# Attention: the product burst of a step cut into two column halves, each ahead of a pair of row-maximum matmuls

## The chip, the cores and the metric

The kernel runs on one core of a Trainium2 chip, as one launch. The metric is the device time of the launch in microseconds (us). The engines named below are TensorE (PE in the rows; PEld is its weight load), VectorE (DVE), ScalarE (ACT), GpSimd (POOL) and SyncE (SP), which issues DMAs. SBUF is the on-chip memory, PSUM the accumulator memory of eight banks into which TensorE writes.

## The reference

Two transformer layers over one sequence of 2048 tokens with 128 features, all in float32. Each layer is a causal attention with 16 heads of 8 dimensions and rotary positions, and a feed-forward part, both with a layer norm ahead and a residual behind. Only the attention is touched. Cut to that, for one layer:

```python
x = x + attention(layernorm(x))          # then x = x + feed_forward(layernorm(x))
# attention, per head: q, k, v of shape [2048, 8]
scores = (q @ k.T) / sqrt(8)             # causal: later keys masked
attn   = softmax(scores)
out    = attn @ v                        # all heads joined, then out @ w_o
```

## The kernel before

**Tiling.** The heads are taken in four groups of four (HG = 4), the queries in four blocks of 512 (BLK), the keys in 16 tiles of 128. A step `s` of a group is one block of queries against one key tile; blocks 0 to 3 need 4, 8, 12 and 16 key tiles, so a group has 40 steps (STEPS), counted through the blocks. In the last four key tiles of a block, only the queries from the tile's own on are computed, so widths go 512, 384, 256, 128.

**What a step is made of.** Exponentials need the row maxima first, so these are found by a separate set of matmuls, 20 steps ahead (LEAD). A step of the loop therefore carries work of two steps:

- *Scores* (line 541), heads 0 to 3, one matmul each, keys by queries. Even heads lie on partitions 0 to 63, odd ones on 64 to 127, so two neighbours can run side by side in the array. ScalarE takes the exponential of each from PSUM into SBUF (line 784). Three banks (TURNING) are used in turn, so a score matmul waits until the exponential three before it is done: score 1 of a step waits for exponential 2 of the step before, score 3 for exponential 0 of the same step.
- *Maxima* (line 512), for step s + 20: queries by keys, in two pairs of heads, each pair in two banks of its own. On the causal diagonal a mask is added by four small matmuls (line 518), and the width is 128, 256, 384 or 512. VectorE reduces a pair at a time (line 675), into `max_parts`. A pair of matmuls waits (`s_read`) until VectorE has read that pair of the step before.
- *Product* (line 554, the function `product`): probabilities of step s - 2 (LAG) times values, four heads in four column strips of the array, accumulated in one bank over all key tiles of a block. It is float32, and the trace shows eight matmul records for four matmuls. Its last matmul signals `pv_done`, for which ScalarE waits before it reuses probability slots (16 of them, four steps) and before it copies a finished block out (line 776). On the diagonal GpSimd masks the probabilities first (line 893).

At the end of blocks come turns of the maxima (line 530) and of the output (line 565), which use the same three banks.

**What sets the order.** Each engine has its own instruction stream, written by loops over the same steps; semaphores join them. In the trace TensorE's matmuls start in the written order. In the function `step` it is: scores 0 and 1, first pair of maxima, product, scores 2 and 3, second pair of maxima. In the last group of a layer, steps 20 to 39 have no maxima left to find; there the output projection and the weight preparation are interleaved. Ahead of step 0 of each layer stand projections of q, k and v, rotary work and the first 20 steps' maxima.

Of the kernel before, what the change touches and what calls it, by code (L numbers as in the profile page):

```python
# [27 lines left out]
P = 128  # L28
T, D = 2048, 128
H, DH = 16, 8  # L30
NT = T // P
BLK = 512
TPB = BLK // P
# [8 lines left out]
VW = 32  # L42
# [7 lines left out]
STEPS = FIRST[NB]  # L50
LEAD = 20
HEAD = STEPS - LEAD
LAG = 2
NSLOT = 16
S_BANKS, E_BANKS, O_BANK, X_BANK = 0, 4, 6, 7
# [4 lines left out]
def block_of(step):  # L60
    return max(b for b in range(NB) if FIRST[b] <= step)
# [27 lines left out]
def build(nc, x_in, w_qkv, w_o0, log_scale, w1, b1, w2, b2, w_q, w_k, w_v, w_o1, w_gate, w_up, w_down, out):  # L89
    ctx = ExitStack()  # L90
    with ctx:
        def sb(name, shape, dt):
            return ctx.enter_context(nc.sbuf_tensor(name, shape, dt))

        def sem(name):
            return ctx.enter_context(nc.semaphore(name))
# [8 lines left out]
        VG = sb("v_group", [P, NT, HG, VW], FP32)  # L105
# [28 lines left out]
        PS = ctx.enter_context(nc.psum_tensor("ps", [P, 8, 512], FP32))  # L134
# [10 lines left out]
        PR = WORK[:, 0:NSLOT * BLK].rearrange("p (s n) -> p s n", s=NSLOT)  # L145
# [206 lines left out]
        def attention(layer):  # L352
# [6 lines left out]
            e_full, e_done, masked = sem(L + "exp_in"), sem(L + "exp_done"), sem(L + "masked")  # L359
            pv_done, o_kept, o_turned = sem(L + "pv_done"), sem(L + "o_kept"), sem(L + "o_turned")  # L360
# [5 lines left out]
            high, mid, low, doubled = sem(L + "high"), sem(L + "mid"), sem(L + "low"), sem(L + "doubled")  # L366
# [40 lines left out]
            def exp_step(s):  # L407

                b = block_of(s)
                kt = s - FIRST[b]  # L410
                return b, kt, P * max(0, kt - TPB * b)

            def beside(g, s, nxt):

                return (g, s + LEAD) if s < HEAD else (nxt, s - HEAD) if nxt is not None else None

            def maxima_ended(g, s, nxt, ago):

                t = s + LEAD - ago
                who, t = (g, t) if t < STEPS else (nxt, t - STEPS)  # L420
                return (who, M_END[t]) if t in M_END and who is not None else None

            def block_ended(g, s, prev, ago):

                t = s - ago
                who, t = (g, t) if t >= 0 else (prev, t + STEPS)
                return (who, M_END[t]) if t in M_END and who is not None else None
# [8 lines left out]
            def wait_for(eng, sem, value):  # L436

                if value > 0:
                    eng.wait_ge(sem, value)

            def heads(g, j):

                return slice(ROWS * (j % 2), ROWS * (j % 2) + ROWS), 2 * g + j // 2
# [9 lines left out]
            def turning_bank(s, kind, n):  # L453
                return TURNING[USES.index((s % STEPS, kind, n)) % len(TURNING)]
# [9 lines left out]
            def bank_free(g, s, kind, n, prev):  # L464

                at = USES.index((s, kind, n)) - len(TURNING)
                while True:
                    if at < 0 and prev is None:
                        return e_done, 0
                    s, kind, n = USES[at % len(USES)]  # L470
                    before = 0 if at >= 0 else -1
                    if kind == "exp":
                        return e_done, g * (4 * STEPS) + (before * 4 * STEPS + 4 * s + n + 1)
                    if kind == "max":
                        ahead = 1 if s >= HEAD + M_TURN else 0
                        if g + before + ahead != NG:
                            return m_kept, g * NB + ((before + ahead) * NB + n + 1)
                    if kind == "out":
                        behind = 1 if s < O_TURN else 0
                        if g + before - behind >= 0:  # L480
                            return o_ready, g * NB + ((before - behind) * NB + n + 1)
                    at -= len(TURNING)
# [19 lines left out]
            def tensor(pe):  # L502
                def maxima(g, t, pairs=(0, 1)):

                    b, c, q, w = max_step(t)
                    at = P * (TPB * b + q)
                    for pair in pairs:
                        wait_for(pe, s_read, g * (2 * STEPS) + (2 * t + pair - 1))
                        for j in (2 * pair, 2 * pair + 1):
                            rows, slot = heads(g, j)  # L510
                            rows = slice(rows.start, rows.start + MROW)
                            last = pe.matmul(PS[:, S_BANKS + j, 0:w], QA[rows, slot, at:at + P],  # L512
                                             KA[rows, slot, BLK * c:BLK * c + w], start=True, stop=(c < b))
                        if c == b:
                            for part in range(2):
                                for j in (2 * pair, 2 * pair + 1):
                                    rows, _ = heads(g, j)
                                    last = pe.matmul(PS[:, S_BANKS + j, w - P:w], IDH[rows, part, :], CMH[rows, part, :],  # L518
                                                     start=False, stop=(part == 1))
                        last.then_inc(s_full, 1)  # L520
# [13 lines left out]
                def scores(g, s, j, prev):  # L534

                    b, kt, q0 = exp_step(s)
                    if kt == 0 and j == 0:
                        wait_for(pe, m_written[b], g * 64 + 64)
                    rows, slot = heads(g, j)
                    wait_for(pe, *bank_free(g, s, "exp", j, prev))  # L540
                    pe.matmul(PS[:, turning_bank(s, "exp", j), 0:BLK - q0], KA[rows, slot, kt * P:(kt + 1) * P],  # L541
                              QA[rows, slot, BLK * b + q0:BLK * (b + 1)], start=True, stop=True).then_inc(e_full, 1)

                def product(g, s):

                    b, kt, q0 = exp_step(s)
                    if kt == 0:
                        wait_for(pe, o_kept, g * NB + b)
                        wait_for(pe, v_loaded, g * NB + (b + 1))
                    wait_for(pe, e_done, g * (4 * STEPS) + 4 * (s + 1))  # L550
                    if kt >= TPB * b:
                        wait_for(pe, masked, g * NT + (kt + 1))
                    for j in range(HG):
                        last = pe.matmul(PS[VW * j:VW * (j + 1), O_BANK, q0:BLK], VG[:, kt, j, :],  # L554
                                         PR[:, (4 * s + j) % NSLOT, 0:BLK - q0],
                                         start=(kt == 0), stop=(kt == TPB * (b + 1) - 1))
                    last.then_inc(pv_done, 1)

                def turn_output(g, b, at=None):

# [12 lines left out]
                def step(g, s, prev, nxt):  # L573
                    at = beside(g, s, nxt)
                    scores(g, s, 0, prev)
                    scores(g, s, 1, prev)
                    if at:
                        maxima(*at, (0,))
                    if s >= LAG:
                        product(g, s - LAG)  # L580
                    elif prev is not None:
                        product(prev, STEPS + s - LAG)
                    scores(g, s, 2, prev)
                    scores(g, s, 3, prev)
                    if at:
                        maxima(*at, (1,))
                    if who := maxima_ended(g, s, nxt, M_TURN):
                        turn_max(*who, (g, s, "max", who[1], prev))
                    if who := block_ended(g, s, prev, O_TURN):
                        turn_output(*who, (g, s, "out", who[1], prev))  # L590
                    if g == NG - 1 and s >= HEAD:
                        if s == PREPARE:
                            pe.wait_ge(s_read, NG * 2 * STEPS)
                        if layer == 0:
                            for n in TURN_WEIGHTS.get(s, ()):
                                turn_weights(pe, n)
                        if s in TURN_ATT:
                            pe.wait_ge(w_kept, len(TURNED))
                            turn_attention(pe, layer, TURN_ATT[s])
                        if s in PROJECT_ATT:  # L600
                            project_attention(pe, layer, PROJECT_ATT[s])
# [60 lines left out]
                for s in range(STEPS - LAG, STEPS):  # L662
                    product(NG - 1, s)
# [509 lines left out]
```

## Time and profile before

| | |
|---|---|
| runs, median of 3 | 1092.87 us (1090.52 to 1094.15) |
| profiled execution | 1096.72 us, span 1095.0 us |
| busy, share of the span | PE 928.3 us (85%), DVE 842.5 (77%), ACT 723.2 (66%), POOL 188.1 (17%) |
| product matmuls, line 554 | 308.4 us busy |
| maxima, line 675 | 652.6 us busy |
| exponentials, line 784 | 590.3 us busy |

The span is the time from the first to the last instruction on the chip; the execution's own time has 1.7 us around it. Busy times of TensorE have modelled ends and overlap, so a share of 85% doesn't say that it is at its peak. The two attention loops take most of the span; the stretches below are of the second layer, where the granted clock is whole.

### The profile page before, as it was taken

Reading aid. Unit: us, or ns where it says so; the run is one execution under the profiler, and the core shown is the slowest. Engines: PE = TensorE matmul, PEld = TensorE weight load, DVE = VectorE, ACT = ScalarE, POOL = GpSimd, SP = SyncE. Lnnn points to the kernel's source line nnn. Section 1 sums busy time; section 2 is a strip of 40 time slices with the busy share of each in tenths; the row PEclk is TensorE's granted clock in tenths of the full one; section 3 lists DMA queues with packets and bytes.
Section 4 is the critical chain, followed back from the end, with each engine's and each line's share of the span. In section 5 each row is a group of like instructions: output and inputs, shape, how many; then the busy total and the mean of one; then the engine's idle time right before and its main releaser. Section 6 shows DMA issues by size and latency. Waiting matters only on the chain.

```text
span 1095.0 us, 19180 instructions
## 1 busy us (share of the span) xinstructions
PE 928.3 (85%) x7461; PEld 352.1 (32%) x7461; DVE 842.5 (77%) x1212; ACT 723.2 (66%) x1539; POOL 188.1 (17%) x427
## 2 busy tenths in 40 slices
PE   2666999899989998988985679998999899888988
PEld 1542232223222322223654422322232232222246
DVE  7789978897898788754678899788878878893253
ACT  3851778777777777766457337777777777777652
POOL 4430111201020112102023310102011211211000
PEclk9875999999999999989898669999999999999889
DMA  3000000000000000000000000000000000000001
GB/s 101 1 1 2 1 2 2 1 2 2 2 1 2 2 1 2 2 1 1 1 1 1 1 2 2 2 2 2 1 2 2 2 1 2 2 2 1 1 1 39
DMA packets 8378, 5.43 MB, mean 5 GB/s; under 512 B 1376, under 2 KB 8160, under 8 KB 8288
## 3 DMA queue, kind: packets, MB, share of 16 engines
q1 hardware_dynamic: 7472, 4.13, 1.4%
q8 instruction: 59, 0.97, 0.4%
q14 instruction: 31, 0.25, 0.1%
q10 hardware_dynamic: 816, 0.08, 0.1%
HBM read 2.76 MB, written 1.05 MB: 3 GB/s over the span
## 4 chain that ended last, share of the span: by engine, by line
PE 53%; ACT 20%; DVE 20%; issue 4%; DMA 2%; SPq 1%; POOL 0%; POOLq 0%; DVEq 0%; ACTq 0%
PE ps L554 20%; ACT work L784 16%; PE ps L541 15%; DVE max_parts L675 14%; PE ps L512 4%; PE ps L1011 3%; PE ps L518 2%; PE ps L635 2%; PE ps L1021 2%; PE ps L619 1%; ACT work L776 1%; SPq L492 1%; DMA q_and_k_all<-neg_max_rows 1%; PE ps L963 1%; DVE x_norm L345 1%
## 5 line engine op out<-in xcount | busy, mean ns | idle before, releaser
L784 ACT ACTIVATE work<-ps 128x512 f32<-128x512 f32 (+3 forms) x1280 | 590.3, 540 | 257.4 <-PE ps L541 252.5
L675 DVE TENSOR_REDUCE max_parts<-ps 128x2 f32<-128x1024 f32 (+3 forms) x640 | 652.6, 1058 | 116.3 <-PE ps L518 94.2
L541 PE MATMUL ps<-q_and_k_all 64*128 64x512 bf16 (+3 forms) x1280 | 333.5, 361 | 72.9 <-ACT work L784 52.7
L512 PE MATMUL ps<-q_and_k_all 48*128 48x512 bf16 (+3 forms) x1280 | 278.3, 368 | 37.4 <-DVE max_parts L675 34.2
L554 PE MATMUL ps<-work,v_group 128*32 128x512 f32 (+3 forms) x2560 | 308.4, 554 | 1.5 <-POOL work L893 1.5
L541 PEld LDWEIGHTS ps<-q_and_k_all 64*128 64x128 bf16 x1280 | 89.4, 93 | 438.9 <-ACT work L784 354.8
L893 POOL TENSOR_SCALAR_AFFINE_SELECT work<-work 128x512 f32<-128x512 f32 x128 | 81.8, 639 | 407.3 <-ACT work L784 407.3
L518 PE MATMUL ps<-causal_halves,ident_halves 64*128 64x128 bf16 x1024 | 91.0, 221 | 0.0
L512 PEld LDWEIGHTS ps<-q_and_k_all 48*128 48x128 bf16 x1280 | 65.0, 95 | 79.5 <-DVE max_parts L675 75.6
L554 PEld LDWEIGHTS ps<-work,v_group 128*32 128x32 f32 x2560 | 50.8, 108 | 84.6 <-ACT work L784 43.8
L518 PEld LDWEIGHTS ps<-causal_halves,ident_halves 64*128 64x128 bf16 x1024 | 64.6, 98 | 24.8 <-issue 0.4
L635 PE MATMUL ps<-ident_b,work 128*128 128x128 bf16 x512 | 44.7, 267 | 19.3 <-ACT work L850 19.3
L807 ACT COPY q_and_k_all<-ps 128x512 int32<-128x512 int32 x64 | 35.7, 588 | 28.8 <-PE ps L635 28.4
L866 POOL CAST neg_max_bf<-neg_max 128x16 bf16<-128x16 f32 x32 | 7.5, 236 | 255.8 <-DVE neg_max L681 255.8
L635 PEld LDWEIGHTS ps<-ident_b,work 128*128 128x128 bf16 x512 | 41.5, 124 | 23.3 <-ACT work L850 21.3
L693 DVE RECIPROCAL o_recip<-ps 128x16 f32<-128x16 f32 x32 | 7.9, 248 | 34.8 <-PE ps L565 34.8
L609 PE MATMUL ps<-ident_f,x_norm 128*128 128x128 f32 x32 | 6.3, 333 | 23.8 <-DVE x_norm L345 23.8
L619 PE MATMUL ps<-w_qkv_sb,v_group 128*128 128x384 f32 x64 | 24.8, 538 | 0.4 <-ACT v_all L798 0.4
L859 POOL COPY v_group<-v_all 128x144 f32<-128x144 f32 x32 | 9.8, 320 | 84.4 <-PE ps L554 84.2
L922 POOL COPY work<-work 128x256 int32<-128x256 int32 x32 | 18.9, 617 | 30.4 <-ACT work L814 30.4
L565 PE MATMUL ps<-ident_f,work 128*128 128x128 f32 x128 | 22.0, 297 | 1.6 <-ACT work L776 1.6
L926 POOL COPY work<-work 128x128 int32<-128x128 int32 x32 | 16.7, 548 | 37.1 <-ACT work L839 37.1
(130 smaller groups left out, 579.7 us busy)
## 6 DMA issues: line engine op xcount, KB each, us to landing
q_and_k_all<-neg_max_rows SPq DMA_DIRECT2D x128, 3.0 KB
x_res<-in_L_attn_x SPq DMA_DIRECT2D x4, 256.0 KB, 5.6
out_x<-x_res SPq DMA_DIRECT2D x4, 256.0 KB, 2.3
w_t<-in_L_ffn_w SPq DMA_DIRECT2D x2, 256.0 KB, 5.7
w_qkv_sb<-in_L_attn_w_qkv SPq DMA_DIRECT2D x1, 192.0 KB, 5.0
w_gate_t<-in_L_ffn_w_gate SPq DMA_DIRECT2D x1, 192.0 KB, 4.9
w_up_t<-in_L_ffn_w_up SPq DMA_DIRECT2D x1, 192.0 KB, 5.0
w_down_t<-in_L_ffn_w_down SPq DMA_DIRECT2D x1, 192.0 KB, 4.8
```

The lines of the kernel that those rows point to most:

```text
L512: last = pe.matmul(PS[:, S_BANKS + j, 0:w], QA[rows, slot, at:at + P], KA[rows, slot, BLK * c:BLK * c + w], start=True, stop=(c < b))
L518: last = pe.matmul(PS[:, S_BANKS + j, w - P:w], IDH[rows, part, :], CMH[rows, part, :], start=False, stop=(part == 1))
L541: pe.matmul(PS[:, turning_bank(s, "exp", j), 0:BLK - q0], KA[rows, slot, kt * P:(kt + 1) * P], QA[rows, slot, BLK * b + q0:BLK * (b + 1)], ...
L554: last = pe.matmul(PS[VW * j:VW * (j + 1), O_BANK, q0:BLK], VG[:, kt, j, :], PR[:, (4 * s + j) % NSLOT, 0:BLK - q0], start=(kt == 0), stop ...
L565: last = pe.transpose(PS[:, out_bank(b), q * P:(q + 1) * P], OT[:, q * P:(q + 1) * P], IDF[:, :])
L619: last = pe.matmul(PS[:, TPU * (u % 2) + t, 0:3 * D], XNV[:, at:at + P], WQKV[:, layer, :], start=True, stop=True)
L635: last = pe.transpose(bank_bf(E_BANKS + n % 3)[:, (TPU * k + t) * P:(TPU * k + t + 1) * P], ASM[u % 2][:, f // 2, t, h:h + 2, :].rearrange ...
L675: dve.tensor_reduce(MX[:, c, q, 2 * pair:2 * pair + 2], PS[:, S_BANKS + 2 * pair:S_BANKS + 2 * pair + 2, 0:w], AX.X, ALU.max)\
L784: act.activation(PR[:, e % NSLOT, 0:BLK - q0], PS[:, turning_bank(s, "exp", j), 0:BLK - q0], ACT.Exp, scale=SCALE).then_inc(e_done, 1)
L807: act.copy(dst, PS[:, E_BANKS + n % 3, :].bitcast(I32).rearrange("p (s n) -> p s n", s=4))\
L893: pool.affine_select(out=v, in_=v, compare_op=ALU.is_ge, fill=0.0, base=0, pattern=[[0, HG], [1, P]], channel_multiplier=-1).then_inc(mask ...
L1011: pe.matmul(bank(n % 4), w[:, c * P:(c + 1) * P], xs, start=True, stop=True).then_inc(hid_full, 1)
```

## The change

The product of a step is cut into two halves of its columns, each a burst of four matmuls (one per head) that writes its own columns of the accumulator bank. The first half goes behind scores 0 and 1 and ahead of the first pair of maxima, the second behind scores 2 and 3 and ahead of the second pair. A product for the first key tile of a block, or of at most 128 columns, stays whole and goes out where the first half would. The waits of the product stand before the first half; `pv_done` is signalled by the last burst.

```diff
-                def product(g, s):
+                def product(g, s, half=None):
                     b, kt, q0 = exp_step(s)
+                    whole = kt == 0 or BLK - q0 <= P
+                    if whole and half == 1:
+                        return
...
-                    wait_for(pe, e_done, g * (4 * STEPS) + 4 * (s + 1))
-                    if kt >= TPB * b:
-                        wait_for(pe, masked, g * NT + (kt + 1))
+                    if half != 1:
+                        wait_for(pe, e_done, g * (4 * STEPS) + 4 * (s + 1))
+                        if kt >= TPB * b:
+                            wait_for(pe, masked, g * NT + (kt + 1))
+                    mid = (BLK - q0) // 2
+                    lo, hi = (0, BLK - q0) if whole or half is None else (0, mid) if half == 0 else (mid, BLK - q0)
                     for j in range(HG):
-                        last = pe.matmul(PS[VW * j:VW * (j + 1), O_BANK, q0:BLK], VG[:, kt, j, :],
-                                         PR[:, (4 * s + j) % NSLOT, 0:BLK - q0],
+                        last = pe.matmul(PS[VW * j:VW * (j + 1), O_BANK, q0 + lo:q0 + hi], VG[:, kt, j, :],
+                                         PR[:, (4 * s + j) % NSLOT, lo:hi],
                                          start=(kt == 0), stop=(kt == TPB * (b + 1) - 1))
-                    last.then_inc(pv_done, 1)
+                    if hi == BLK - q0:
+                        last.then_inc(pv_done, 1)
+
+                def product_behind(g, s, prev, half):
+                    if s >= LAG:
+                        product(g, s - LAG, half)
+                    elif prev is not None:
+                        product(prev, STEPS + s - LAG, half)
...
                     scores(g, s, 1, prev)
+                    product_behind(g, s, prev, 0)
                     if at:
                         maxima(*at, (0,))
-                    if s >= LAG:
-                        product(g, s - LAG)
-                    elif prev is not None:
-                        product(prev, STEPS + s - LAG)
                     scores(g, s, 2, prev)
                     scores(g, s, 3, prev)
+                    product_behind(g, s, prev, 1)
                     if at:
                         maxima(*at, (1,))
```

In TensorE's stream, a step on the causal diagonal of the maxima (group 0, step 18: scores of 512 columns in line 541, maxima in 512, masks in 518, product in 554) stands like this before:

```order
L541 MATMUL ps<-q_and_k_all 128x512 x2
L512 MATMUL ps<-q_and_k_all 128x384 x2
L518 MATMUL ps<-causal_halves,ident_halves 128x128 x4
L554 MATMUL ps<-work,v_group 32x512 x4
L541 MATMUL ps<-q_and_k_all 128x512 x2
L512 MATMUL ps<-q_and_k_all 128x384 x2
L518 MATMUL ps<-causal_halves,ident_halves 128x128 x4
```

The same step in the changed kernel, where the product has line 561:

```order
L541 MATMUL ps<-q_and_k_all 128x512 x2
L561 MATMUL ps<-work,v_group 32x256 x4
L512 MATMUL ps<-q_and_k_all 128x384 x2
L518 MATMUL ps<-causal_halves,ident_halves 128x128 x4
L541 MATMUL ps<-q_and_k_all 128x512 x2
L561 MATMUL ps<-work,v_group 32x256 x4
L512 MATMUL ps<-q_and_k_all 128x384 x2
L518 MATMUL ps<-causal_halves,ident_halves 128x128 x4
```

The one burst of 512 columns between maxima and scores 2 and 3 is gone; a burst of 256 stands ahead of each pair of maxima. Steps with full maxima look the same without line 518.

Where the product is that of a block's first key tile (group 0, step 6), TensorE's stream before reads:

```order
L541 MATMUL ps<-q_and_k_all 128x512 x2
L512 MATMUL ps<-q_and_k_all 128x512 x2
L554 MATMUL ps<-work,v_group 32x512 x4
L541 MATMUL ps<-q_and_k_all 128x512 x2
L512 MATMUL ps<-q_and_k_all 128x512 x2
```

and in the changed kernel:

```order
L541 MATMUL ps<-q_and_k_all 128x512 x2
L561 MATMUL ps<-work,v_group 32x512 x4
L512 MATMUL ps<-q_and_k_all 128x512 x2
L541 MATMUL ps<-q_and_k_all 128x512 x2
L512 MATMUL ps<-q_and_k_all 128x512 x2
```

Here the whole burst has moved ahead of the first pair of maxima, and the two pairs of maxima stand with only two scores between them. On the other engines no instruction is added, removed or moved.

## Rows read from the trace of the kernel before

**Rows 1.** List of waits, whole span: waiter, releaser, total us, times, longest us.
```profile
ACT work L784 <- PE ps L541: 252.5, 303, 22.6
DVE max_parts L675 <- PE ps L518: 94.2, 164, 2.4
```

**Rows 2.** Windows of seven stretches: length, busy us of PE, PEld, DVE, ACT, POOL; clock.
```profile
745.93:754.84 8.91, 7.89 (x101) 3.61 (x97) 6.94 (x9) 5.69 (x18) 2.91 (x6) 1.00 0.01 2
754.84:785.54 30.70, 27.34 (x210) 7.41 (x209) 29.44 (x32) 23.80 (x51) 3.61 (x9) 1.00 0.01 2
785.54:796.11 10.57, 9.68 (x98) 3.43 (x96) 6.37 (x9) 7.98 (x17) 0.00 (x0) 1.00 0.01 2
796.11:805.65 9.54, 8.84 (x99) 3.42 (x97) 6.79 (x11) 5.85 (x17) 3.37 (x9) 1.00 0.00 1
805.65:816.47 10.82, 9.91 (x79) 3.00 (x77) 10.55 (x12) 9.25 (x18) 1.31 (x6) 1.00 0.01 3
816.47:827.08 10.61, 9.72 (x94) 3.21 (x92) 6.41 (x9) 8.02 (x17) 0.32 (x1) 1.00 0.01 2
827.08:847.13 20.05, 18.22 (x138) 4.14 (x137) 18.87 (x19) 14.53 (x34) 4.11 (x11) 1.00 0.01 2
```

**Rows 3.** Timeline, one full step: start us, duration us, engine, line, operation.
```profile
835.39 1.06 PE L554 MATMUL ps<-work,v_group 128*32 128x512 f32 x8
...
836.39 0.39 PE L541 MATMUL ps<-q_and_k_all 64*128 64x512 bf16 x2
...
836.62 0.38 PE L512 MATMUL ps<-q_and_k_all 48*128 48x512 bf16 x2
...
836.82 2.06 ACT L784 ACTIVATE work<-ps 128x512 f32<-128x512 f32 x4 [0.54 <-PE ps L541]
836.84 0.38 PE L541 MATMUL ps<-q_and_k_all 64*128 64x512 bf16 x1
837.04 2.35 DVE L675 TENSOR_REDUCE max_parts<-ps 128x2 f32<-128x1024 f32 x2 [0.25 <-PE ps L512]
...
837.47 0.39 PE L541 MATMUL ps<-q_and_k_all 64*128 64x512 bf16 x1 [0.25 <-ACT work L784]
...
838.00 1.06 PE L554 MATMUL ps<-work,v_group 128*32 128x512 f32 x8
```

**Rows 4.** Timeline, masked step: maxima of 256 columns, their masks, the next score.
```profile
820.31 0.27 PE L512 MATMUL ps<-q_and_k_all 48*128 48x256 bf16 x2
...
820.42 0.28 PE L518 MATMUL ps<-causal_halves,ident_halves 64*128 64x128 bf16 x4
...
820.53 0.37 PE L541 MATMUL ps<-q_and_k_all 64*128 64x512 bf16 x1
```

**Rows 5.** Timeline, a product burst of 256 columns and the matmul behind it.
```profile
847.13 0.64 PE L554 MATMUL ps<-work,v_group 128*32 128x256 f32 x8
...
847.70 0.39 PE L541 MATMUL ps<-q_and_k_all 64*128 64x512 bf16 x2
```

**Rows 6.** Groups by line, then by shape, whole span: busy us, mean ns | idle before.
```profile
L675 DVE TENSOR_REDUCE max_parts<-ps 128x2 f32<-128x1024 f32 (+3 forms) x640 | 652.6, 1058 | 116.3 <-PE ps L518 94.2 <-PE ps L512 17.5
...
L675 DVE TENSOR_REDUCE max_parts<-ps 128x2 f32<-128x1024 f32 x448 | 523.4, 1216 | 29.3 <-PE ps L512 17.5 <-PE ps L518 8.3
```

**Rows 7.** Timeline of TensorE, last half group of the second layer: bursts and paired scores.
```profile
1012.21 1.93 PE L554 MATMUL ps<-work,v_group 128*32 128x512 f32 x8
...
1025.64 1.06 PE L554 MATMUL ps<-work,v_group 128*32 128x512 f32 x8
...
1028.04 1.06 PE L554 MATMUL ps<-work,v_group 128*32 128x512 f32 x8
...
1032.83 0.39 PE L541 MATMUL ps<-q_and_k_all 64*128 64x512 bf16 x2
1033.15 1.06 PE L554 MATMUL ps<-work,v_group 128*32 128x512 f32 x8
```

**Rows 8.** Windows: the stretch with the lower granted clock (PEclk).
```profile
1011.50:1021.70 10.20, 9.83 (x38) 1.94 (x37) 0.55 (x2) 5.55 (x11) 0.00 (x0) 0.50 0.01 2
```

## The prediction

> **What bounds the kernel now.** I read the list of waits first. Two engines wait for TensorE: ScalarE's exponentials wait 252.5 us in all for score matmuls, and VectorE's maxima wait 94.2 us for the mask matmuls of line 518 [rows 1]. So neither reader of PSUM is saturated, although TensorE is not doing useful work all the time either: its score matmuls wait in turn for ScalarE. That is a circle, and the question is which wait closes it.
>
> The second view cuts one group of heads (40 steps, 101.2 us, second layer, undisturbed clock) at the starts of product bursts, into steps 0-3, 4-15, 16-19, 20-23, 24-27, 28-31 and 32-39 in this order [rows 2]. Subtract VectorE's busy time from each stretch. In steps 4-15, 24-27 and 32-39, where the maxima are full (two reductions of 2 x 512), VectorE is idle for 1.26, 0.27 and 1.18 us only: these 24 steps are nearly VectorE's own time. In steps 16-19 and 28-31 it is idle for 4.20 and 4.20 us, in 20-23 for 2.75, in 0-3 for 1.97: there the maxima lie on the causal diagonal, are narrower, and something else sets the pace. Idle sums to 15.8 us per group, which is the ceiling of what any reordering can give in the steps with maxima.
>
> The third view, one full step in order of time, names that something [rows 3]. The burst at 835.39 lets scores 2 and 3 go at 836.39, 1.00 us later. Their exponential starts at 836.82 (0.43 later). Score 1 of the next step needs the bank that exponential 2 frees, and goes at 837.47 (0.65 later). Together with the first pair of maxima, which run behind it, it holds TensorE until the next burst at 838.00 (0.53). 1.00 + 0.43 + 0.65 + 0.53 = 2.61, exactly the distance of the two bursts. So one circle, ScalarE -> score 1 -> maxima -> whole product -> score 2 -> ScalarE, sets the step; four exponentials need 2.06 us of it and then ScalarE stands still 0.54; two reductions take 2.35 from start to end, one 1.22 [rows 3, 6], so 1.13 each, 2.26 a step. In masked steps the mask matmuls lengthen the same circle: a pair of maxima of 256 columns takes 0.11, its masks 0.11 more [rows 4], and four steps take 10.6 us.
>
> **The change part by part.** Per group 32 of the 40 products are halved (eight stay whole: the first key tile and the last, 128 columns wide, of each of the four blocks), 256 in the kernel.
>
> *Price of halving, TensorE.* A burst of 512 columns costs 1.00 from its start to the next matmul [rows 3], one of 256 costs 0.57 (847.13 to 847.70) [rows 5]. Two halves cost 1.14, 0.14 more. The way into a burst costs too: a pair of scores takes 0.23 (836.39 to 836.62) [rows 3] but 0.32 when a burst follows (1032.83 to 1033.15) [rows 7], so each entry is 0.09. One more burst thus costs 0.14 + 0.09 = 0.23 us of TensorE; 256 of them, 59 us. If all of it fell on the path and nothing was gained, that is the loss; if it hides wholly, nothing. A burst of 192 columns (from 384) has no row; the straight line through 256 and 512 gives 0.46, and it can't exceed 0.57. I take 0.46; it touches three products per group.
> The Trainium skill's TensorEngine Tiling, Key Properties, speaks against the change: switching the tiling mode drains the engine, and the halves double the switches between the scores' row tiles and the product's column tiles. Its Instruction Overhead gives about 60 cycles a matmul, by which my estimate for the eight additional matmuls is 0.2 us at 2.4 GHz, 51 us in all; no row splits the price into drain and overhead, but the rows' 0.23 is near.
>
> *What goes from the circle.* Between score 1 and score 2 there is now half a burst: 0.65 + 0.32 + 0.57 + 0.22 (a pair of maxima, 836.62 to 836.84 [rows 3]) + 0.43 = 2.19 in place of 2.61. A second circle of the same length runs through score 3, the second half and score 0. TensorE's own sum for a step of 512 columns is 2 x (0.32 + 0.57 + 0.22) = 2.22. VectorE's is 2.26. So three limits come to lie within 0.07 us, and VectorE is last in full steps.
>
> *Masked steps 16-19 and 28-31.* All products there are halved. A pair of maxima with masks costs 0.17, 0.22, 0.28, 0.33 for 128 to 512 columns (0.055 per 128 columns, plus 0.11). TensorE's sum is 1.78 plus twice that: 2.12, 2.22, 2.34, 2.44, in all 9.12; the circle is shorter each time (at most 2.30). I take 9.2 for 10.6: -1.4, a third of VectorE's idle time. There are seven such stretches per layer (the last group has only the first), 14: **-19.6 us**.
> *Masked steps 20-23* (six): the same third of 2.75, -0.9 each: **-5.4**. *Steps 0-3* (eight): two of four products stay whole there, so half that share of 1.97, -0.3: **-2.6**.
> *Full steps*: VectorE's idle 2.71 per group is all there is; half of it, 1.3 in three groups and 0.6 in the last, both layers: **-9**.
> *The last half group of each layer* has no maxima. There bursts are 2.40 apart (1025.64, 1028.04) [rows 7] = 0.65 + 0.32 + 1.00 + 0.43; with halves 1.97. Of the 20 steps I count ten with bursts of 512 at full clock; 0.43 each are 4.3. In the 10.2 us in which the clock is 1.2 GHz (granted 0.50) [rows 8] a burst lasts 1.93 against 1.06 [rows 7]; some three steps lose half of 1.93 less an entry, about 0.85 each, 2.6. Two layers: **-13.8**.
>
> Sum: -50.4. The profiled execution took 1096.72 us (span 1095.0), so 1046.3 in its terms; it lies 3.85 above the median of the runs, so 1042.5 against the median, rounded to 1042.
>
> *Costed at nothing.* The product's completion is signalled by the second half, about 1.1 us later in the step than now (scores, half burst, maxima). ScalarE waits for it before it reuses a quarter of the probability slots, four steps on; behind that wait stand its exponentials and so everything, but two steps, over 4 us, lie between. The copy of the output (line 776) waits for a last product of 128 columns, which is whole and now goes ahead of the maxima. GpSimd's masks and loads of V wait for long as it is; queues of DMAs issue nothing new. The first pair of maxima goes out behind half a burst, 0.57 + 0.09 later after score 1. Its cover: VectorE is reducing the other pair for 1.13, and once a pair of banks is free 0.22 and about 0.2 of latency fill it again, leaving some 0.7. Behind a whole 512 burst (four per group) that spare shrinks to 0.3.
>
> **Rivals.**
> *Broken pairs in masked steps.* Scores 0 and 1 (2 and 3) run side by side only if the second doesn't wait alone for its exponential. From the start of exponential 0, score 3 goes at 0.65, the half burst and the maxima put the next score 0 at 0.65 + 0.32 + 0.57 + 0.22 = 1.76; exponential 2 has ended by 2 x 0.47 + 0.65 = 1.59 (0.47 from 2.06 less 0.65, over three). The pair holds by 0.17 us. Where narrow exponentials or turns of the maxima eat that, the masked stretches gain nothing: -50.4 + 25 gives 1068. For it: the margin is thin. Against: a late exponential also delays its successor.
> *Broken pairs everywhere, slower.* Then each halved step pays 2 x 0.22 more, TensorE is the bound with 2.66, against 2.57 on the mean now in full steps (61.57 us over 24 [rows 2]): up to 18 halved full steps x 0.09 = +1.7 per group, and 9.12 + 1.76 = 10.9 for 10.6 in the two masked stretches, +0.6; seven groups' worth +16, less 4 in the last half groups: 1105. It decides as soon as exponential 2 ends more than 0.17 us late in every step. Against it: ScalarE has 0.54 us of idle time per step to catch up.
> The skill's drain rule above pushes to this side: were a drain dearer behind paired scores than in the rows, this would be the outcome.
> *No gain.* VectorE is the limit in 61.6 of 101.2 us of a group; if the 59 us of added bursts eat what the other steps give, the time stays within 3 us of 1093.
> *More.* If the clock stays at 2.4 GHz in the last half groups and VectorE's idle time in full steps vanishes wholly, another 9 us there and 2 x 2.6 in the last half groups go (three bursts' excess of 0.87 per layer): 1028. The granted clock was 1.00 throughout the group of [rows 2] and fell only where maxima had ended [rows 8], so denser matmuls could keep it up.
>
> **How the numbers follow.** Forecast 0.70, with its own range 1027 to 1058 (masked stretches that gain between 0.7 and 2.2 each, the clock either way); broken pairs in masked steps 0.13; no gain 0.05; slower 0.08; better than 1027 0.04. A difference of 0.3%, 3.3 us, is about what can be told from no change here. So faster 0.87, same 0.05, slower 0.08. For 8 in 10 the range goes down to 1025 and up to 1070, which takes in most of the first rival.
>
> **What would show it.** Bursts of line 561 at about 0.57 for 256 columns with 4608 matmuls in all (2560 now plus 256 x 8). Two bursts per step, about 1.1 us apart; a full step near 2.27 with VectorE's reductions back to back; steps 16-19 near 9.2 us; the last half group near 2.0 a step. VectorE's idle time ahead of the maxima falls from 116 us [rows 6] to some 80. Wrong it would be if score 1 (or 3) stands alone ahead of a burst with a wait for ScalarE, if a 256 burst behind paired scores costs more than 0.57, or if reductions wait for the first pair of maxima in full steps.

## The result and the profile after

The changed kernel takes 1062.86 us in the median (1062.15 to 1064.66, four runs), the kernel before 1092.48 beside it: ratio 0.9732 with a 95% interval of 0.9711 to 0.9753, 29.6 us less. The profiled execution took 1063.39 us (span 1061.6), against 1096.72 (span 1095.0) before. The forecast was 1042, range 1025 to 1070: right in sign, inside the range, and 21 us too good; the forecast's own range, 1027 to 1058, it misses.

The groups by line on the page of the changed kernel (busy us, mean ns, then idle time ahead and what ended it) stand first, that of the maxima as in [rows 6]; the two lines of the list of waits that answer to [rows 1] follow:

```profile
L796 ACT ACTIVATE work<-ps 128x512 f32<-128x512 f32 (+3 forms) x1280 | 601.1, 535 | 210.7 <-PE ps L541 195.1
L687 DVE TENSOR_REDUCE max_parts<-ps 128x2 f32<-128x1024 f32 (+3 forms) x640 | 647.3, 1059 | 90.8 <-PE ps L518 75.2
L561 PE MATMUL ps<-work,v_group 128*32 128x256 f32 (+3 forms) x4592 | 357.5, 384 | 0.8 <-POOL work L905 0.8
```

```profile
ACT work L796 <- PE ps L541: 195.1, 255, 22.6
...
DVE max_parts L687 <- PE ps L518: 75.2, 134, 2.1
```

ScalarE's wait for scores fell from 252.5 to 195.1 us, VectorE's idle time ahead of the maxima from 116.3 [rows 6] to 90.8 (some 80 were forecast). The chain that ended last was PE 53%, ACT 20%, DVE 20% of the span before and is DVE 44%, PE 41%, ACT 8% now: the circle through ScalarE no longer sets most of the steps.

The same seven stretches as in [rows 2], again cut at starts of product bursts (length, busy us of PE, PEld, DVE, ACT, POOL, then the clock):

```profile
726.39:735.67 9.28, 8.21 (x119) 3.95 (x117) 7.17 (x10) 6.23 (x17) 2.81 (x5) 1.00 0.01 4
735.67:766.05 30.38, 27.23 (x270) 8.69 (x268) 29.13 (x31) 23.82 (x50) 3.63 (x9) 1.00 0.01 2
766.05:775.53 9.48, 9.31 (x130) 3.47 (x128) 6.39 (x11) 8.67 (x16) 0.00 (x0) 1.00 0.01 2
775.53:784.90 9.37, 8.95 (x134) 3.70 (x133) 7.50 (x11) 6.04 (x16) 3.56 (x9) 1.00 0.01 3
784.90:795.53 10.63, 9.90 (x90) 3.23 (x88) 9.89 (x11) 8.82 (x17) 1.08 (x5) 1.00 0.00 1
795.53:805.01 9.48, 9.31 (x130) 3.46 (x128) 6.40 (x11) 8.67 (x16) 0.33 (x1) 1.00 0.01 2
805.01:823.57 18.56, 17.72 (x198) 5.66 (x196) 18.24 (x18) 14.66 (x32) 4.22 (x11) 1.00 0.01 3
```

| steps | before | after | change, cut at bursts | change, by first exponentials | forecast |
|---|---|---|---|---|---|
| 0-3 | 8.91 | 9.28 | +0.37 | -0.13 | -0.3 |
| 4-15, 24-27, 32-39 | 61.57 | 59.57 | -2.00 | -0.87 | -1.3 |
| 16-19 | 10.57 | 9.48 | -1.09 | -1.36 | -1.4 |
| 20-23 | 9.54 | 9.37 | -0.17 | -0.28 | -0.9 |
| 28-31 | 10.61 | 9.48 | -1.13 | -1.36 | -1.4 |
| group | 101.20 | 97.18 | -4.02 | -4.01 | -5.3 |

The change moves the first burst to an earlier place in its step, so the cuts at bursts give a stretch other work after than before: VectorE is busy 58.86 us in the full stretches before and 57.26 after, though its reductions are the same. The fifth column, from the first exponential of one step to that of another, doesn't move with the burst; step times go by it from here on.

In the masked stretches PE is now busy 9.31 of 9.48 us and VectorE 6.4: there TensorE itself is the limit. The masked step, in order of time:

```profile
799.12 0.64 PE L561 MATMUL ps<-work,v_group 128*32 128x256 f32 x8
...
799.70 0.28 PE L512 MATMUL ps<-q_and_k_all 48*128 48x256 bf16 x2
...
799.82 0.28 PE L518 MATMUL ps<-causal_halves,ident_halves 64*128 64x128 bf16 x4
...
799.93 0.38 PE L541 MATMUL ps<-q_and_k_all 64*128 64x512 bf16 x2
...
800.24 0.64 PE L561 MATMUL ps<-work,v_group 128*32 128x256 f32 x8
```

Half a burst 0.58, maxima 0.12, masks 0.11, scores 0.31: 1.12, twice a step. Both scores run as a pair (x2) without a wait, so the first rival (broken pairs) did not come about in the masked steps.

Of VectorE's idle time that is left, most lies in the masked steps. Where an accumulator of the maxima is turned round (line 530) and copied by VectorE (line 700), a full step has some too:

```profile
809.28 0.39 PE L530 MATMUL ps<-ident_b,neg_max_bf 128*12 128x128 bf16 x4
...
809.60 0.39 PE L541 MATMUL ps<-q_and_k_all 64*128 64x512 bf16 x2
...
809.92 0.64 PE L561 MATMUL ps<-work,v_group 128*32 128x256 f32 x8
...
810.49 0.39 PE L512 MATMUL ps<-q_and_k_all 48*128 48x512 bf16 x2
...
810.92 0.40 DVE L700 COPY neg_max_rows<-ps 12x512 bf16<-12x512 bf16 x1
...
811.38 0.39 PE L541 MATMUL ps<-q_and_k_all 64*128 64x512 bf16 x2 [0.50 <-DVE neg_max_rows L700]
...
811.70 0.64 PE L561 MATMUL ps<-work,v_group 128*32 128x256 f32 x8
...
812.27 0.39 PE L512 MATMUL ps<-q_and_k_all 48*128 48x512 bf16 x2
...
812.71 2.35 DVE L687 TENSOR_REDUCE max_parts<-ps 128x2 f32<-128x1024 f32 x2 [0.25 <-PE ps L512]
```

The turn takes one of the three banks that the scores use. The copy that frees it stands behind two whole reductions on VectorE, so scores 2 and 3 wait 0.50 for it; behind those scores stands the half burst (0.57), and only behind that the second pair of maxima. VectorE, which caused the wait, then starves for 0.25 us.

### The profile page after: what moved, and what is told of

Its sections match the earlier page's. It is cut to its first block, busy times and chain, and to the rows that moved or that the text cites. A ratio compares the mean times of both kernels' runs of the same rounds, so it can differ in the third digit from the quotient of the medians.

```text
span 1061.6 us, 23244 instructions
## 1 busy us (share of the span) xinstructions
PE 918.0 (86%) x9493; PEld 385.5 (36%) x9493; DVE 839.4 (79%) x1212; ACT 734.1 (69%) x1539; POOL 188.1 (18%) x427
## 4 chain that ended last, share of the span: by engine, by line
DVE 44%; PE 41%; ACT 8%; issue 3%; DMA 2%; SPq 2%; POOL 0%; POOLq 0%; DVEq 0%; ACTq 0%
DVE max_parts L687 37%; PE ps L561 14%; PE ps L541 8%; PE ps L512 5%; ACT work L796 4%; PE ps L1023 3%; PE ps L647 2%; PE ps L1033 2%; PE ps L518 2%; PE ps L631 2%; SPq L492 1%; DMA q_and_k_all<-neg_max_rows 1%; ACT work L788 1%; PE ps L975 1%; DVE x_norm L345 1%
## 5 line engine op out<-in xcount | busy, mean ns | idle before, releaser
L796 ACT ACTIVATE work<-ps 128x512 f32<-128x512 f32 (+3 forms) x1280 | 601.1, 535 | 210.7 <-PE ps L541 195.1
L687 DVE TENSOR_REDUCE max_parts<-ps 128x2 f32<-128x1024 f32 (+3 forms) x640 | 647.3, 1059 | 90.8 <-PE ps L518 75.2
L561 PE MATMUL ps<-work,v_group 128*32 128x256 f32 (+3 forms) x4592 | 357.5, 384 | 0.8 <-POOL work L905 0.8
L541 PE MATMUL ps<-q_and_k_all 64*128 64x512 bf16 (+3 forms) x1280 | 266.1, 354 | 33.3 <-ACT work L796 15.8
L512 PE MATMUL ps<-q_and_k_all 48*128 48x512 bf16 (+3 forms) x1280 | 239.4, 370 | 52.1 <-DVE max_parts L687 49.2
L512 PEld LDWEIGHTS ps<-q_and_k_all 48*128 48x128 bf16 x1280 | 61.7, 93 | 286.3 <-DVE max_parts L687 168.2
L561 PEld LDWEIGHTS ps<-work,v_group 128*32 128x32 f32 x4592 | 90.9, 108 | 134.9 <-issue 115.6
L518 PE MATMUL ps<-causal_halves,ident_halves 64*128 64x128 bf16 x1024 | 74.3, 221 | 0.0
L518 PEld LDWEIGHTS ps<-causal_halves,ident_halves 64*128 64x128 bf16 x1024 | 50.9, 98 | 13.6 <-issue 0.7
```

The costliest lines, as they stand in the source:

```text
L561: last = pe.matmul(PS[VW * j:VW * (j + 1), O_BANK, q0 + lo:q0 + hi], VG[:, kt, j, :], PR[:, (4 * s + j) % NSLOT, lo:hi], start=(kt == 0), ...
L687: dve.tensor_reduce(MX[:, c, q, 2 * pair:2 * pair + 2], PS[:, S_BANKS + 2 * pair:S_BANKS + 2 * pair + 2, 0:w], AX.X, ALU.max)\
L796: act.activation(PR[:, e % NSLOT, 0:BLK - q0], PS[:, turning_bank(s, "exp", j), 0:BLK - q0], ACT.Exp, scale=SCALE).then_inc(e_done, 1)
```

## The experiments

Theory A: the gain fell short because at the turns a late score now carries half a burst ahead of VectorE's next maxima. Rivals: the bursts that stayed whole, ahead of the first maxima, starve VectorE (B); the price of narrow bursts eats the gain (C); the order and not the halving gives it (D). Numbers by step are distances of the first exponentials of successive steps in one group of the second layer.

**Order alone, nothing halved (D).**

```diff
-                    whole = kt == 0 or BLK - q0 <= P
+                    whole = True
```

> No product is halved; each goes whole ahead of the first pair of maxima instead of behind it. The circle ScalarE, score 1, whole product, maxima, score 2 keeps its length of 2.61 us, and the first maxima come 1.1 us later: by the theory 1093 to 1115 us, so the gain is all from the halves. If the place ahead of the maxima were what gains: 1065 to 1085 us.

Measured: 1113.63 us, ratio 1.0177 (1.0148 to 1.0205): slower than before by 21 us in the medians (1092.70 beside it). A group took 103.17 us where before took 101.20, and VectorE's idle time was 136.2 us, against 116.3 before. Rival D falls: the order alone gains nothing.

**Halving alone, both halves in the place of the whole burst.**

```diff
-                    product_behind(g, s, prev, 0)
                     if at:
                         maxima(*at, (0,))
+                    product_behind(g, s, prev, 0)
+                    product_behind(g, s, prev, 1)
                     scores(g, s, 2, prev)
                     scores(g, s, 3, prev)
-                    product_behind(g, s, prev, 1)
```

> Both halves one behind the other in the old place, between the first pair of maxima and score 2; nothing moved. The theory of the circle (score 2 goes when the whole product is through): the circle grows from 2.61 to 2.75 us by the price of a second burst, 1095 to 1112 us, slower than before. If shorter bursts gain by themselves: below 1085 us.

Measured: 1094.17, ratio 0.9999 (0.9981 to 1.0017): no change. TensorE's timeline of a full step of this kernel:

```profile
821.41 1.07 PE L561 MATMUL ps<-work,v_group 128*32 128x256 f32 x16
822.41 0.39 PE L541 MATMUL ps<-q_and_k_all 64*128 64x512 bf16 x2
...
824.02 1.07 PE L561 MATMUL ps<-work,v_group 128*32 128x256 f32 x16
```

Sixteen records of 256 columns take the 1.00 us of eight of 512, and the step is 2.61 as in [rows 3], not the 2.75 that was expected. So eight more matmuls cost next to nothing; the 0.23 us that I priced come from leaving and entering the burst. Neither the order alone nor the halving alone gains: only the two together do.

**Whole products back behind the first maxima (B).**

```diff
-                    if whole and half == 1:
+                    if whole != (half == 2):
                         return
...
                         maxima(*at, (0,))
+                    product_behind(g, s, prev, 2)
```

The last two products of a layer are issued accordingly.

> The changed kernel, but the products that stay whole (first key tile and last tile of a block, 8 of 40 a group) go back behind the first pair of maxima. Theory (a whole burst ahead of the first pair of maxima starves VectorE, 0.67 us of idle time seen at 791.45 us of the changed kernel): about 0.5 us comes back at each of some 30 first-key-tile products, so 1045 to 1055 us against 1063 of the changed kernel. Rival (the gain was lost to the price of the additional bursts alone): no change, 1060 to 1065 us.

Measured: 1062.35, ratio 0.9722 (0.9698 to 0.9745), the same as the change within the intervals. The wait that the theory started from stands in the changed kernel behind a whole burst, in step 26:

```profile
791.45 4.62 DVE L687 TENSOR_REDUCE max_parts<-ps 128x2 f32<-128x1024 f32 x4 [0.67 <-PE ps L512]
```

It is gone with this edit, but step 26 takes 2.93 as in the change; step 4 took 2.62 (2.65), steps 7, 15 and 27 again 3.07. The 8 us or more that the theory expected did not come: rival B falls.

**Only products of 512 columns halved (C).**

```diff
-                    whole = kt == 0 or BLK - q0 <= P
+                    whole = kt == 0 or q0 > 0
```

> The changed kernel, but products of 384 and 256 columns (8 a group) stay whole too, ahead of the first pair of maxima. Rival (price of the additional bursts, 0.23 us each, where no circle is shortened): 64 bursts fewer, up to 15 us faster, 1048 to 1058 us. Theory (whole bursts ahead of the first maxima starve VectorE): no better or worse, 1062 to 1070 us.

Measured: 1076.86, ratio 0.9851 (0.9827 to 0.9874), 14 us slower than the change by the two medians. Apart from step 4 (3.18, as with the order alone) most step times are within 0.1 of the change's or below them (32 to 39 the same within 0.01), so the narrow bursts' price is not what eats the gain. What is longer are single steps at half the clock, step 6 (4.45 for 2.93) and 14 (4.16 for 2.64) in this group; with the change's times for these two the group of 100.36 would take 97.3, the change's 97.2, and C falls:

```profile
743.10:746.50 3.40, 3.40 (x16) 0.63 (x15) 1.19 (x3) 1.12 (x3) 0.00 (x0) 0.53 0.01 3
763.60:767.00 3.40, 3.40 (x16) 0.63 (x15) 2.00 (x3) 1.34 (x4) 0.00 (x0) 0.53 0.02 5
```

Granted clock 0.53: a whole burst of 512 columns in the first of them takes 1.93 us, as in [rows 7]. There are seven such spells in this kernel's groups; at 1.5 us each they are about the 11.4 us by which its span is longer than the change's.

**The turns ahead of the second maxima, the copy between the two reductions (A).** On TensorE turns of maxima and output move ahead of the second pair; on VectorE the copy or normalisation that frees their bank moves between the step's two reductions (the function `reduce` gets the pairs as an argument).

```diff
                     product_behind(g, s, prev, 1)
-                    if at:
-                        maxima(*at, (1,))
...
                         turn_output(*who, (g, s, "out", who[1], prev))
+                    if at:
+                        maxima(*at, (1,))
...
-                        reduce(*at)
+                    if lead_at:
+                        reduce(*lead_at, (0,))
...
                         normalise(*at)
+                    if lead_at:
+                        reduce(*lead_at, (1,))
```

> The changed kernel, with the turns of maxima and output ahead of the second pair of maxima on TensorE, and VectorE's copy or normalisation between its two reductions instead of behind both. Theory (in the eight steps a group around a turn a score waits for the bank that VectorE's copy frees, and the next pair of maxima stands behind that score and half a burst): the copy is done one reduction, 1.13 us, earlier, and steps 4, 8, 16, 28, 33, 34 give back 0.2 to 0.4 each, 1048 to 1056 us. Rival (the place ahead of the maxima costs everywhere, turns have no part): 1060 to 1066 us.

Measured: 1044.29, ratio 0.9557 (0.9541 to 0.9573). The same place as above in this kernel:

```profile
796.72 0.39 PE L530 MATMUL ps<-ident_b,neg_max_bf 128*12 128x128 bf16 x4
...
797.04 0.39 PE L512 MATMUL ps<-q_and_k_all 48*128 48x512 bf16 x2
...
797.26 0.60 PE L541 MATMUL ps<-q_and_k_all 64*128 64x512 bf16 x2
...
797.67 0.40 DVE L700 COPY neg_max_rows<-ps 12x512 bf16<-12x512 bf16 x1
...
797.80 0.64 PE L561 MATMUL ps<-work,v_group 128*32 128x256 f32 x8
798.00 1.20 DVE L687 TENSOR_REDUCE max_parts<-ps 128x2 f32<-128x1024 f32 x1
...
798.37 0.39 PE L512 MATMUL ps<-q_and_k_all 48*128 48x512 bf16 x2
798.60 0.38 PE L541 MATMUL ps<-q_and_k_all 64*128 64x512 bf16 x2
```

From the turn to the copy's start 0.95 instead of 1.64 us, and the scores at 798.60 wait for nothing. Steps 4, 23 and 34 go from 2.65, 2.67 and 2.89 to 2.03, 2.13 and 2.44, more than expected; the group goes from 97.19 to 94.45, VectorE's idle time from 90.8 to 71.0 us. Over both layers' groups and the first halves of the last that is 18.0 us; the last half groups were 2.3 us longer in the profiled execution, with the clock lower in the second layer's too (0.71 between 964 and 974 us); the medians differ by 18.6. Theory A holds: about 18 of the missing 21 us were lost to the order around the turns. Whether TensorE's part of the edit or VectorE's does it, this run doesn't say.

**The halves behind the maxima.** The other way to uncouple the maxima from the half burst:

```diff
-                    product_behind(g, s, prev, 0)
                     if at:
                         maxima(*at, (0,))
+                    product_behind(g, s, prev, 0)
...
-                    product_behind(g, s, prev, 1)
                     if at:
                         maxima(*at, (1,))
+                    product_behind(g, s, prev, 1)
```

> Halves as in the change, but each behind its pair of maxima instead of ahead; whole products behind the first pair, as before the change. The theory of the shortened circle gives the same circle of 2.19 us and takes the whole bursts out of the maxima's way: 1045 to 1058 us, near e1. If standing ahead of the maxima is what matters: 1075 us or more.

Measured: 1043.54, ratio 0.9547 (0.9521 to 0.9573); the group 94.40, VectorE idle 71.7 us. (The whole products move behind the first maxima with it, which by itself gained nothing above.) VectorE's copy still stands behind both reductions, but the half burst now stands ahead of the late scores and fills their wait, and the maxima go out directly behind the scores:

```profile
791.66 0.64 PE L561 MATMUL ps<-work,v_group 128*32 128x256 f32 x8
791.77 0.40 DVE L700 COPY neg_max_rows<-ps 12x512 bf16<-12x512 bf16 x1
792.10 1.20 DVE L687 TENSOR_REDUCE max_parts<-ps 128x2 f32<-128x1024 f32 x1
...
792.23 0.39 PE L541 MATMUL ps<-q_and_k_all 64*128 64x512 bf16 x2
...
792.46 0.38 PE L512 MATMUL ps<-q_and_k_all 48*128 48x512 bf16 x2
```

0.23 after the scores, where the change takes 0.89 (811.38 to 812.27). Two different edits at the same wait give the same 94.4 us, though not step by step: against the run before, steps 4 and 23 are 0.24 longer, steps 0, 11 and 12 shorter by nearly as much together.

**As that, and the first key tile's product halved too.** Only products of 128 columns stay whole.

```diff
-                    whole = kt == 0 or BLK - q0 <= P
+                    whole = BLK - q0 <= P
...
-                    if kt == 0:
+                    if kt == 0 and half != 1:
...
-                                         start=(kt == 0), stop=(kt == TPB * (b + 1) - 1))
+                                         start=(kt == 0 and lo == 0), stop=(kt == TPB * (b + 1) - 1))
```

> As the run with the halves behind the maxima (1043.5 us), and the product of a block's first key tile is halved too (its second half accumulates onto the cleared bank). Theory: the four steps a group that still carry a whole burst of 512 (2.93, 2.64, 2.93, 2.17 us in steps 6, 14, 26, 2) are held by the old circle; three of them lose about 0.4 us, some 23 in the kernel, so 1030 to 1038 us. Rival (what holds these steps is a turn of the maxima or the copy of the output): 1041 to 1046 us.

Measured: 1031.57, ratio 0.9436 (0.9423 to 0.9449), the fastest median of all. Steps 6 and 26, which carry such a product, go from 2.93 to 2.70 (0.4 less was expected), step 14, which carries one too, from 2.64 to 2.69; steps 7, 15 and 27 behind them go from 2.97 to 2.83.

**That with the turns moved as well.** The three edits in one kernel, VectorE's as in the run with the turns moved:

```diff
                     scores(g, s, 3, prev)
-                    if at:
-                        maxima(*at, (1,))
-                    product_behind(g, s, prev, 1)
...
                         turn_output(*who, (g, s, "out", who[1], prev))
+                    if at:
+                        maxima(*at, (1,))
+                    product_behind(g, s, prev, 1)
```

> Halves behind the maxima, first key tiles halved, turns between the reductions. If the causes are separate, their gains add: 1020 to 1034 us. If VectorE or TensorE is the bound by then: 1035 to 1043 us, no better than the best of the single ones.

Measured: 1038.3, ratio 0.9498 (0.9485 to 0.9511): slower than the one before, so the two cures don't add. Both take the same wait away, and with the turn ahead of the maxima steps 7 and 15 are longer (3.16 for 2.83; the turn itself waits 0.19 for an exponential), also step 33 (2.92 for 2.45).

**The change, with whole products in the six steps of the last half group that turn or project the attention.**

```diff
-                    product_behind(g, s, prev, 0)
+                    joint = g == NG - 1 and (s in TURN_ATT or s in PROJECT_ATT)
+                    product_behind(g, s, prev, None if joint else 0)
...
-                    product_behind(g, s, prev, 1)
+                    if not joint:
+                        product_behind(g, s, prev, 1)
```

> The changed kernel, with the products of steps 31 to 36 of the last group of a layer whole again (12 bursts fewer). There TensorE also turns and projects the attention (0.66 and 1.16 us a step). Theory: in these six steps TensorE's own sum is the bound, and each separate burst is a pure loss of 0.23 us, so 12 x 0.23 = 2.8 us come back, 1059 to 1062 us, and the bursts of steps 32 to 36 lie 2.4 to 2.9 us apart instead of 2.6 to 3.1. Rival (these steps wait for VectorE's copies of the attention): no difference, and the distances stay.

Measured: 1057.4, ratio 0.9687 (0.967 to 0.9704), 5.5 us below the change by the medians. TensorE's timeline of one such step (34, with a projection), first of the change, then of this kernel:

```profile
1002.66 0.64 PE L561 MATMUL ps<-work,v_group 128*32 128x256 f32 x8
1003.23 0.63 PE L541 MATMUL ps<-q_and_k_all 64*128 64x512 bf16 x2
1003.79 0.64 PE L561 MATMUL ps<-work,v_group 128*32 128x256 f32 x8
1004.36 1.16 PE L975 MATMUL ps<-w_o_sb,work 128*128 128x128 f32 x8
1005.45 0.39 PE L541 MATMUL ps<-q_and_k_all 64*128 64x512 bf16 x2
1005.77 0.64 PE L561 MATMUL ps<-work,v_group 128*32 128x256 f32 x8
```

```profile
999.97 1.06 PE L561 MATMUL ps<-work,v_group 128*32 128x512 f32 x8
1000.97 0.39 PE L541 MATMUL ps<-q_and_k_all 64*128 64x512 bf16 x2
1001.28 1.16 PE L977 MATMUL ps<-w_o_sb,work 128*128 128x128 f32 x8
1002.38 0.39 PE L541 MATMUL ps<-q_and_k_all 64*128 64x512 bf16 x2
1002.70 1.07 PE L561 MATMUL ps<-work,v_group 128*32 128x512 f32 x8
```

From burst to burst 2.73 instead of 3.11 (the step ahead of it, with a turn, 2.88 instead of 2.62). A projection (1.16) or a turn (0.66) stands in each of these steps, and a burst more is a loss over the six: they took 17.11 us and take 15.88 with whole bursts, in either layer. That is 2.5 us of the 3.2 by which the spans differ (2.8 were expected); what the rest of the 5.5 comes from is open, and the runs of this kernel spread over 3.4 us.

**The fastest kernel with that edit.** `joint` is put into the kernel with the first key tile halved.

> Halves behind the maxima, first key tiles halved (1031.6 us), and products of steps 31 to 36 of the last group whole. If the loss in the projection steps is the price of separate bursts: 1027 to 1031 us. If the clock falls for want of matmuls there, or VectorE holds these steps: 1031 to 1036 us.

Measured: 1032.22, ratio 0.9452 (0.9434 to 0.947), against 0.9436 (0.9423 to 0.9449): no gain that can be told (the profiled executions differ by 2.0 us in its favour, the medians by 0.7 the other way). The projection steps are shorter by the same 1.2 us, but in the profiled execution a stretch of the second layer's last half group ran at a lower clock, which it had not in the kernel without `joint`:

```profile
946.90:953.80 6.90, 6.04 (x38) 1.42 (x41) 0.00 (x0) 5.25 (x11) 0.00 (x0) 0.54 0.00 0
```

## Why the prediction was right in sign and 21 us off in size

**Right: the circle and its price.** Full steps in which the circle was last (32 and 35) went from 2.61 to 2.24, between the circle's forecast 2.19 and VectorE's 2.26. Half a burst cost 0.57, one of 192 columns 0.465 (0.46 taken), the way in 0.32. In the masked steps TensorE's own sum is what binds: steps 17, 18 and 19 took 2.25, 2.34 and 2.44, forecast 2.22, 2.34 and 2.44; stretches 16-19 and 28-31 gave 1.36 each, forecast 1.4. What was mistaken is only what the price is made of. I called near an estimate from the Trainium skill's overhead of about 60 cycles per matmul (TensorEngine Tiling, Instruction Overhead). Sixteen records at 1.00 us show no such overhead. The Trainium skill's TensorEngine Tiling, Key Properties, by which a change of tiling mode drains the engine, fits the runs: contiguous halves cost nothing, separated ones 0.23 each; whether that is a drain, no run shows. Small counts were off too: four products a group have 384 columns, not three, four more have 256, whose halves of 128 got no price, and the last product but one of each layer goes out whole, so the trace has 4592 matmuls of line 561 for 4608.

**The step that failed: "Costed at nothing", its last lines.** I gave the first pair of maxima a spare of some 0.7 us behind half a burst, as if the score ahead of them came in time, and the second pair, which got half a burst ahead of it as well, I left out. At the turns the score does not come in time: it waits for a bank that VectorE frees, and then 0.57 of product stand between that score and VectorE's next work. Step 16 took 2.46 where TensorE's sum is 2.12; steps 4 and 23 grew from 2.44 and 2.28 to 2.65 and 2.67. So full steps gave 0.87 a group where 1.3 was forecast, and 20-23 gave 0.28 where 0.9 was (2.23 and 1.01 with the turns moved). With the wait removed in either of two ways the group took 94.4, 6.8 below before and better than the 5.3 forecast. The step costs 18 to 19 us of the kernel, about what was missing; the other errors nearly cancel beside it. The same lines put the bursts that stay whole at nothing, with a spare of 0.3; halving those of the first key tile too, behind the maxima, gave 12 us more (1043.54 to 1031.57).

**The last half groups, -13.8, were mis-sized.** In the second layer steps 20 to 39 went from 49.47 to 44.78 us (first exponential of the one to that of the other), -4.7 of the forecast -6.9. The steps that carry no other work took 2.02 (forecast 1.97) and the lower clock of [rows 8] was gone. But the steps that I counted as gainers, ten and three at the lower clock, take in most of 31 to 36, and these lose (+1.16 together): turns and projections of the attention stand in them, and each burst more adds to TensorE's own sum. In the first layer the lower clock stayed, and the half group gained 0.36 (50.52 to 50.16):

```profile
456.20:466.50 10.30, 9.26 (x47) 2.10 (x47) 4.50 (x9) 7.05 (x14) 0.00 (x0) 0.50 0.01 2
```

**A difference that belongs to one execution.** In the first layer the groups and the first half of the last fell by 17.5 us together, in the second by 12.2. Of the 5.3 us between them 4.0 are three spells at half clock in the first layer of the profiled execution before (at 219.6, 342.5 and 444.9 us), which that of the change has not. They also show that the prediction was wrong in saying that the clock fell only where maxima had ended. That execution had a mean granted clock of 0.933; of the 34 executions of before with a clock on record, 29 had 0.937 or more and took 1089.3 to 1095.8 us. So it isn't shown that the change takes such spells away.

**The sum.** Groups and first halves gave -29.7 (forecast -36.6), 4.0 of it by these spells, last half groups -5.1 (-13.8), work around them +1.4: -33.4 by the spans. The medians differ by less, 29.6: the profiled execution of before lay 4.2 us above its median of these runs, about what the spells took, that of the change 0.5 above its own, while the forecast had taken both to lie 3.85 above. Without the spells the groups and first halves gave 25.7 and miss 10.9, the last half groups 8.7, the work around 1.4: together the 21 us.

**Partly luck.** The range went up to 1070 to take in broken pairs in masked steps, and these pairs held. That 1062.86 lies in it all the same is luck: another cause, put at nothing, took some 18 us.

**A broken pair after all.** Steps 7, 15 and 27 grew from 2.82 to 3.07. The only wait that the trace shows on TensorE there is that of score 1, which stands alone behind the step with a whole burst, as in step 27:

```profile
792.31 0.39 PE L541 MATMUL ps<-q_and_k_all 64*128 64x512 bf16 x1 [0.25 <-ACT work L796]
```

With the first key tile halved too (halves behind the maxima) this wait is gone and the steps take 2.83, TensorE's own sum with the turn of 0.6 in it. So the rival of broken pairs holds for three steps of a group.

## What to carry to other kernels

Cutting a long burst pays where a circle of waits runs through it, and only if the pieces stand in different halves of the circle: here neither the cut nor the move gained alone. Before it is costed, look at the few steps of a period that differ from the others (turns of accumulators, interleaved projections): there a piece put ahead of a bottleneck engine's next work adds its own length to whatever delays its neighbour; in this kernel it paid to put the bottleneck's feed first and the product behind it. Leave work whole in steps where the engine's own sum is the limit.

## What the runs showed of the hardware that was not expected

- Eight matmul records of 512 columns cut into sixteen of 256 without other matmuls between took 1.00 us as before; the 0.23 us per additional burst came where scores and maxima stood between the halves.
- The granted clock fell to half in single steps of an even loop: seven times in the groups of the kernel with the narrower products whole, at some 1.5 us each (4.45 for 2.93 in step 6), never in those of the change, in one profiled execution each. Its mean granted clock was 0.922 to 0.930 in all five executions, the change's 0.939 or 0.940 in all four, so the difference is of the two kernels; why it falls in these steps no run shows.
